# Two fused convolution layers: conv0's second half one segment earlier, and a new order of the transfers behind it

## The diff under test

conv0's second half, with its splitting on ScalarE and VectorE, moves from segment 4 to segment 3, and conv2's second half with the output add from 3 to 4; the waits for emptied PSUM banks follow. On SyncE the copies of the low part now come first, then both loads of x, then the store. The first load of x had been issued earlier, after conv0's first half. A wait is added for the ring of x1 buffers.

```diff
@@ sync, step(n), behind the turn of x1 and load_xr(n)
-                if exists(n + 1):
-                    sp.wait_ge(conv0_done, 2 * n + 1)
-                    load_x(n + 1, 0)
+                if exists(n):
+                    sp.wait_ge(y_lo, 2 * n + 2)
+                    sp.wait_ge(y_hi_b, 2 * n + 2)
+                    copy_low(n)
+                    if exists(n + 1):
+                        sp.wait_ge(conv0_done, 2 * n + 2)
+                        for q in range(2):
+                            load_x(n + 1, q)
                 if exists(n - 4):
                     sp.wait_ge(out_ready, 2 * (n - 4) + 2)
                     store(n - 4)
-                if exists(n):
-                    if exists(n + 1):
-                        sp.wait_ge(conv0_done, 2 * n + 2)
-                        load_x(n + 1, 1)
-                    sp.wait_ge(y_lo, 2 * n + 2)
-                    sp.wait_ge(y_hi_b, 2 * n + 2)
-                    copy_low(n)
@@ tensor, step(n)
                 hidden(n, 2)
+                if exists(n):
+                    before_segment(n, 3)
+                    pe.wait_ge(x_loaded[1], 16 * n + 16)
+                    conv0_(1, seg_pair(3))
+                hidden(n, 3)
                 if exists(n - 4):
-                    before_segment(n, 3)
+                    before_segment(n, 4)
                     if exists(n - 3):
                         pe.wait_ge(c1_copied, TURN * (n - 2))
-                    conv2_(n - 4, 1, seg_pair(3))
-                hidden(n, 3)
-                if exists(n):
-                    before_segment(n, 4)
-                    pe.wait_ge(x_loaded[1], 16 * n + 16)
-                    conv0_(1, seg_pair(4))
+                    conv2_(n - 4, 1, seg_pair(4))
                 hidden(n, 4)
@@ scalar, step(n)
+                if exists(n):
+                    high(n, 1, seg_pair(3))
                 relu_hidden(n, 3)
                 if exists(n):
-                    high(n, 1, seg_pair(4))
+                    high_b(n, 1)
                 relu_hidden(n, 4)
-                if exists(n):
-                    high_b(n, 1)
@@ vector
+                if j == 0 and exists(n - X1_RING):
+                    dve.wait_ge(out_ready, 2 * (n - X1_RING) + 2)
@@ vector, step(n)
+                if exists(n):
+                    low(n, 1, seg_pair(3))
+                relu_hidden(n, 3)
                 if exists(n - 4):
-                    add_x1(n - 4, 1, seg_pair(3))
-                relu_hidden(n, 3)
-                if exists(n):
-                    low(n, 1, seg_pair(4))
+                    add_x1(n - 4, 1, seg_pair(4))
```

More of the change, by code:

```diff
@@ L272, in emptied @@
                     pe.wait_ge(y_lo, 2 * n + 1)
-                if i == 3 and exists(n - 4):
-                    pe.wait_ge(out_ready, 2 * (n - 4) + 2)
-                if i == 4 and exists(n):
+                if i == 3 and exists(n):
                     pe.wait_ge(y_hi, 2 * n + 2)
                     pe.wait_ge(y_lo, 2 * n + 2)
+                if i == 4 and exists(n - 4):
+                    pe.wait_ge(out_ready, 2 * (n - 4) + 2)
                 if i == 5 and exists(n - 1):
```

## What the kernel has to compute

```
y   = conv3x3(x, conv_w)                  # "conv0", x: 32 images x 16 channels x 256 x 256, f32
x1  = x + w2 @ relu(w1 @ y + b1) + b2     # "hidden" (128 wide) and "update"
c1  = relu(conv3x3(x1, d1) + e1)          # "conv1"
out = conv3x3(c1, d2) + e2 + x1           # "conv2"
```

## The kernel as it stood

| what | value |
|---|---|
| time, median of three | 4007.68 us |
| the profiled execution: its time, its span | 3986.92 us, 3985.1 us |
| TensorE busy | 3771.0 us, 95% |
| VectorE, ScalarE busy | 57%, 48% |
| granted TensorE clock, mean | 0.988 |
| DMA queue q1: 947.64 MB, share of 16 engines | 79.9% |
| from issue to landing, median: load of x, load of xr, store of out | 11.2, 7.8, 9.3 us |
| the same, copies into ya and into yb | 6.7, 7.1 us |
| output add (L442), ReLU on VectorE (L422), one | 1284, 1277 ns |
| in the chain near 2000 us: end of conv0's second half to the same point one block on | 31.1 us |
| in the same chain: start of segment 8's hidden product to the end of segment 3 | 11.1 us |
| a TensorE segment with a convolution: 2.73 us, and 0.67 us for its hidden product | 3.4 us |

### Profiler output for the unedited kernel

One profiled execution on the slowest core, in us unless ns is written; L12 is line 12 of the kernel. 1 busy time (PEld: TensorE's weight loads), 2 busy tenths in 40 slices (PEclk: granted clock), 3 DMA queues, 4 the chain that ended last, 5 costly groups with the idle time before them and its releaser, 6 DMA issues.

```text
span 3985.1 us, 117066 instructions
## 1 busy us (share of the span) xinstructions
PE 3771.0 (95%) x53664; PEld 1178.9 (30%) x53664; DVE 2270.9 (57%) x2068; ACT 1899.2 (48%) x1807; POOL 737.9 (19%) x266
## 2 busy tenths in 40 slices
PE   6999999999999999999999999999999999999997
PEld 1323233323333232232322233322323233223332
DVE  3555555555565565555555555655555555555553
ACT  3444444444455454444444444444444444444542
POOL 2211121121121121112111211211112112111210
PEclk8999999999999999999999999999999999999998
DMA  6888887888888888888888888888878788888874
GB/s 189 250 235 236 241 258 232 246 251 244 240 257 246 241 261 238 236 241 253 239 239 240 249 238 244 254 239 239 241 235 253 232 242 248 243 234 248 260 240 137
DMA packets 175446, 955.13 MB, mean 240 GB/s; under 512 B 42224, under 2 KB 42864, under 8 KB 75888
## 3 DMA queue, kind: packets, MB, share of 16 engines
q1 hardware_dynamic: 174960, 947.64, 79.9%
HBM read 406.41 MB, written 135.27 MB: 136 GB/s over the span
## 4 chain that ended last, share of the span: by engine, by line
PE 52%; DMA 23%; SPq 14%; ACT 9%; issue 1%; DVE 0%
PE banks L220 30%; DMA yb<-y_low 21%; PE banks L259 13%; PE banks L312 9%; SPq L152 7%; SPq L153 6%; ACT ya L377 3%; ACT hid L372 3%; ACT yb L381 3%; DMA c_turned<-c_sb 2%; ACT c_sb L386 0%; SPq L157 0%; SPq L158 0%; DMA x_sb<-xs 0%; DVE y_low L427 0%
## 5 line engine op out<-in xcount | busy, mean ns | idle before, releaser
L372 ACT ACTIVATE hid<-banks,mix_bias 128x1024 f32<-128x1024 f32 x1032 | 1150.7, 1115 | 1166.3 <-PE banks L312 1165.9
L422 DVE TENSOR_SCALAR hid<-banks,mix_bias 128x1024 f32<-128x1024 f32 x1032 | 1318.0, 1277 | 638.7 <-PE banks L312 638.7
L220 PE MATMUL banks<-x_sb,conv 64*32 64x510 f32 (+1 forms) x18576 | 1446.4, 594 | 9.3 <-DMA x_sb<-xs 8.0
L205 POOL TENSOR_SCALAR xr_sb<-xr_sb,x_bias_at 128x1024 f32<-128x1024 f32 x258 | 730.7, 2844 | 3161.6 <-DMA xr_sb<-xr 3161.6
L259 PE MATMUL banks<-hid,mix 128*32 128x512 f32 x8256 | 959.7, 606 | 0.0
L220 PE MATMUL banks<-c_sb,conv 64*32 64x510 f32 (+1 forms) x6192 | 727.0, 598 | 25.1 <-DMA c_turned<-c_sb 21.1
L220 PE MATMUL banks<-c_turned,conv 64*32 64x510 f32 (+1 forms) x6192 | 726.9, 598 | 0.0
L220 PE MATMUL banks<-x_turned,conv 64*32 64x510 f32 (+1 forms) x6192 | 718.6, 592 | 0.0
L427 DVE TENSOR_TENSOR y_low<-banks,ya 128x1024 fp32r<-128x1024 f32 x258 | 316.0, 1225 | 588.1 <-ACT ya L377 588.1
L434 DVE SCALAR_TENSOR_TENSOR x_sb<-banks,x_keep,xr_sb 128x512 f32<-128x512 f32 x516 | 386.3, 749 | 234.9 <-PE banks L259 224.5
L220 PEld LDWEIGHTS banks<-x_sb,conv 64*32 64x32 f32 x18576 | 394.7, 106 | 391.9 <-issue 343.1
(11 more groups left out here) (16 smaller groups left out, 816.7 us busy)
## 6 DMA issues: line engine op xcount, KB each, us to landing
x_sb<-xs SPq DMA_DIRECT2D x258, 1024.0 KB, 11.2
xr_sb<-xr SPq DMA_DIRECT2D x129, 1024.0 KB, 7.8
x_turned<-x_sb SPq DMA_DIRECT2D x516, 256.0 KB, 4.0
c_turned<-c_sb SPq DMA_DIRECT2D x516, 256.0 KB, 4.0
out<-out_sb SPq DMA_DIRECT2D x129, 1024.0 KB, 9.3
ya<-y_low SPq DMA_DIRECT2D x516, 128.0 KB, 6.7
yb<-y_low SPq DMA_DIRECT2D x516, 128.0 KB, 7.1
conv<-conv_w SPq DMA_DIRECT2D x2, 96.0 KB, 3.1
```

What stands on the lines that cost most here:

```text
L205: nc.gpsimd.tensor_scalar(xr_sb[n % 2][:, k::2, :], xr_sb[n % 2][:, k::2, :], x1_bias_at[:, 2 * n + k:2 * n + k + 1], None, ALU.add).then_ ...
L220: return nc.tensor.matmul(to[:, :, w], weights[rows, tap, :], src[:, :, r], start=(step == 0), stop=(step == 2))
L372: nc.scalar.activation(hid[m % HID_RING][:, 0:2, :], banks[:, 2 * pair:2 * pair + 2, :], ACT.Relu, bias=mix1_bias[:, 0:1]).then_inc(relu_a ...
L422: nc.vector.tensor_scalar(hid[m % HID_RING][:, 2:4, :], banks[:, 2 * pair:2 * pair + 2, :], mix1_bias[:, 0:1], 0.0, ALU.add, ALU.max).then ...
```

## Timing with the edit

The edit cost 18.3% of the run time.

The changed kernel takes 4741.18 us (median of 4, 4735.04 to 4743.09) against 4004.9 us for the kernel before (4000.73 to 4011.89): a ratio of 1.1834, 95% interval 1.1812 to 1.1856. It is slower, by 736 us, far beyond the range that was forecast.

A forecast was written before the change was run, and what follows sets the result against it. TensorE, 95% busy, bounds the kernel; store landing at 18.5 to 20 us, add 1.3, ReLU 0.4 and 11.1 of the rest make blocks 31.3 to 32.8 us against 31.1, 25 to 210 us more: 4110 us, range 3900 to 4240.

The forecast's parts named there:

- the size of the store's wait: Before segment 8's hidden product: store lands 18.5 to 20 us after conv0, plus add's 1.3 us and ReLU's 0.4 us.
- the transfer time ahead of the store: On the DMA queue: copies at 186 GB/s until about 9 us, then two loads and the store, 7.1 us at 441 GB/s.
- The direction: Whole kernel: slower, chance 0.67, against 0.27 faster and 0.06 within 0.2%.
- the wait that takes over: Output add needs single out_sb emptied by the last-issued store, and segment 8's product needs that add; 8.0 us in all before.
- the copies' wait: Before segment 8's hidden product, TensorE's wait for y's low part goes: 160.5 us over 119 blocks, worth some 160 us.
- The sum over the blocks: Block of 31.3 to 32.8 us instead of 31.1, over about 125 blocks: 25 to 210 us more.
- The strongest way to the other side: Store lands within 16.5 us of conv0, transfers overlapping the copies' issue at full rate; whole stall goes, time 3850 us.

## Looking back

### Why the prediction was wrong

**The main cause of the measured outcome.** The store of the output, issued last, landed too late for the only out_sb. VectorE waited 1084.3 us for it in 127 blocks, and TensorE stood idle for 653.9 us before the hidden product of segment 8. With a second out_sb and nothing else changed, the same kernel took 3790.7 us instead of 4741.18. With the store issued in front of both loads of x and the single buffer kept, it took 3800.7 us, 4.9% less than the kernel before. Both undo the loss, so the store's wait is shown to be the cause, and what follows it on TensorE is part of its price.

**The steps that failed** are the size of the store's wait, which the forecast had too small because of the transfer time ahead of the store, and the price of TensorE's clock, for which it had no term. The direction and the wait that takes over were right.

**That the copies' wait would go: right.** It was 160.5 us over 119 waits before and 13.2 us over 2 after. The forecast valued it at some 160 us; once the store no longer stood last, the kernel took 195 us less than the kernel before on the same chip (3996.14 against 3800.7).

**That a store's wait would take its place: right, and too small.** The forecast had the store issued 9.2 us after conv0's end and landed at 18.5 to 20 us. In the block read afterwards it was issued at 10.2 us and landed at 22.3 us. The mis-sized term is the transfer time ahead of the store. The forecast took the copies of y's low part at 186 GB/s, had them done by 9 us, and the two loads and the store at 441 GB/s from there. It had itself put the landing of these copies at about 12 us a few sentences earlier, and the last one landed at 13.2 us. In fact the queue moved 143 to 191 GB/s until 12.4 us, though in most of that time 0.93 to 1.01 of the engines' time was taken, and then 369 to 404 GB/s until 19.4 us. The store landed 2.8 us behind that, which the 2 to 3 us allowed for it cover. So segment 8's product came 23.7 us after conv0's end against 17.9 us of work, a stall of 5.8 us where the sum had 2.3 to 3.8 us; the mean over 126 blocks is 5.2 us.

**The sum over the blocks: too low by its own terms.** The forecast compared one block of 31.1 us, with a stall of about 2 us, with the block to come, and took something off because other stalls before were shorter. Shorter stalls before make the loss larger. (By its own 11.1 + 17.9 us a block without a stall is also 29.0 us, not 29.5.) A stall of 2.3 to 3.8 us in 126 blocks is 290 to 479 us, and less the 160.5 us of before it is some 130 to 320 us more, where the forecast had 25 to 210. The measured idle time grew by 493 us.

**The term that was left out: TensorE's clock.** The sum priced the idle time alone. In the stall of 5.87 us the granted clock fell from 1.00 to 0.50 (2.4 to 1.2 GHz), and the work behind it ran at that level: the same 32 matmuls of the update took 5.48 us there and 3.58 us elsewhere, the hidden product 1.23 instead of 0.67 us. Over the span TensorE was busy for 254 us more with the same instructions, a third of the whole loss of 748 us. The kernel before had shown a 1.8 us stall at a granted clock of 1.00 throughout, so its block gave no price for a longer one. The Trainium skill (TensorE: Matmul & The Clock Gate, section "HAM oscillation — how this bites in real kernels") describes this pattern: a DMA wait in every tile drops the clock, and each tile starts cold again. By that page the price comes back in each block. The trace agrees: behind each of the eight stalls read in it the update took 4.5 to 5.95 us instead of 3.58, and the mean price is 2.0 us per block (254 / 129).

**The order more than the segments.** The forecast treated the change as one. With the order changed alone, and the segments of before, the kernel took 5140.88 us: 8.3 us of stall in each block instead of 5.2. With the segments changed alone and the old order, it took 4192.38 us, 5% more than before, by another wait: SyncE issues in program order, and the store, ready one segment later, held back the copies behind it. The two kernels that gained had the new segments, the copies first, and a store that did not stand last or was not waited for. No run had the old segments with the copies first and the store ahead of the loads, so how much of the gain is due to the segments is not shown.

**The strongest way to the other side** was a store landing within 16.5 us of conv0's end, for 3850 us. With the store in front of the loads it landed at 16.1 us in the block read, the stall was gone, and the time was 3800.7 us, within 50 us of that figure. The order of the change did not give it. The Trainium skill (DMA: Bandwidth & Descriptors, section "Queues, rings and completion order") says that each DMA engine takes the descriptors of a ring in their order. The runs fit that: the store landed a median 11.4 us after its issue behind the two loads, and 6.5 us after it in front of them.

### What to carry to other kernels

When a transfer is moved up a queue, work out the landing of every one that it overtakes, above all of one that frees a single buffer, and give each its deadline; here the loads of x could stand last (with the store in front of them TensorE waited for them 7.8 us in the whole run) and the store could not. Price a repeated stall on TensorE as the idle time plus what the clock loses behind it, unless the trace shows a stall of that very length at the full clock. And where a chain of waits says "issue" in front of a matmul, look in the code at what the instruction waits for, and then at that engine's own waits: here VectorE's row named the store when TensorE's did not.

### What the runs showed of the hardware that was not expected

- Copies from 16 partitions to 16 others within SBUF, 128 KB each, keep the queue full at 143 to 191 GB/s (DMA share 0.99 and 1.01; at 143 GB/s the first load of x was already issued), where loads and stores of 1 MB go at 393 GB/s: at those rates one MB of copies takes it as long as two MB or more of loads. Why they are slower is not shown.
- The cost of the low clock per stall did not grow between the two longest stalls: 0.3 us at a stall of 1.3 us, 0.7 us at 2.5 us, 2.3 us at 5.2 us and again 2.3 us at 8.3 us (TensorE's busy time beyond the 3736.4 us of the kernel with two out_sb buffers, divided by the 119 to 127 waits).
- The queue carries 87.2% of the engines' span without a stall on TensorE (two out_sb buffers), while at 69.9% it caused one in each block: what counts is what stands ahead of the transfer that is waited for, not the mean share.
